# Masked copies of keys and queries for the score maxima, moved from GpSimd to ScalarE in a cross-attention and feed-forward kernel

**Profiler page.** How to read it: one execution, slowest core, us unless ns; L and a number is a source line. 1 busy time by engine, 2 the same in 40 slices (tenths; PEclk the granted TensorE clock), 3 DMA queues, 4 the chain that set the end, 5 groups by cost and what they waited for, 6 DMA issues and landing times.

```text
span 616.6 us, 14596 instructions
## 1 busy us (share of the span) xinstructions
PE 532.1 (86%) x5918; PEld 467.3 (76%) x5918; DVE 421.2 (68%) x1086; ACT 196.4 (32%) x381; POOL 148.3 (24%) x114
## 2 busy tenths in 40 slices
PE   3687789798989899798989898889989898878965
PEld 3687678677978788687977797678978797657855
DVE  3953857758685768578686868477777768686643
ACT  1432344224422343143423442054313342322211
POOL 0504410407040512215040604033040604050010
PEclk9858899889998899998999899898999899997896
DMA  6720002001000200102000200110000000000000
GB/s 207 263 69 1 1 2 70 2 1 69 3 2 36 69 3 2 38 1 70 2 9 28 70 2 1 38 36 35 3 35 1 2 2 1 37 1 1 1 36 34
DMA packets 12637, 19.74 MB, mean 32 GB/s; under 512 B 3540, under 2 KB 3540, under 8 KB 12568
## 3 DMA queue, kind: packets, MB, share of 16 engines
q1 hardware_dynamic: 9928, 13.52, 6.4%
q10 hardware_dynamic: 2640, 5.24, 2.3%
HBM read 14.57 MB, written 4.19 MB: 30 GB/s over the span
## 4 chain that ended last, share of the span: by engine, by line
PE 68%; DVE 14%; issue 9%; ACT 6%; DMA 1%; POOL 0%; DVEq 0%; SPq 0%; ACTq 0%; POOLq 0%
PE fill L1011 37%; PE s_exp L1172 9%; PE o_ps L1111 7%; PE s_exp L1171 3%; PE turn L1158 2%; ACT prob L610 2%; DVE top L906 2%; ACT xn L541 2%; PE turn L1117 2%; PE s_max L1127 1%; PE fill L1086 1%; DVE actT_lo L710 1%; DVE shift L919 1%; DVE qk_masked L745 1%; PE s_exp L1011 1%
## 5 line engine op out<-in xcount | busy, mean ns | idle before, releaser
L610 ACT ACTIVATE prob<-s_exp 128x1024 f32<-128x1024 f32 x64 | 65.7, 1027 | 166.1 <-PE s_exp L1172 165.8
L436 POOL TENSOR_TENSOR k_top<-qk,chan_mask 128x1024 fp32r<-128x1024 f32 x32 | 65.8, 2056 | 210.2 <-ACT qk L519 176.4
L906 DVE TENSOR_REDUCE top<-s_max 128x16 f32<-128x1024 f32 x64 | 78.0, 1220 | 35.3 <-PE s_max L1127 30.5
L1172 PE MATMUL s_exp<-qk_masked 64*128 64x128 f32 x1024 | 94.4, 303 | 0.0
L1172 PEld LDWEIGHTS s_exp<-qk_masked 64*128 64x128 f32 x1024 | 81.1, 193 | 1.1
L1111 PEld LDWEIGHTS o_ps<-v_blk,prob 128*64 128x64 f32 x2048 | 66.1, 140 | 18.2 <-issue 9.6
L1111 PE MATMUL o_ps<-v_blk,prob 128*64 128x18 f32 x2048 | 72.4, 214 | 4.7 <-ACT prob L610 4.6
L475 POOL TENSOR_TENSOR x_y<-x_y,bf_row 128x512 f32<-128x512 f32 x16 | 20.0, 1269 | 212.7 <-DVE x_y L806 212.7
L1171 PE MATMUL s_exp<-shift,pick 64*128 64x128 bf16 x512 | 59.2, 221 | 5.9 <-DVE shift L919 5.8
L519 ACT ACTIVATE qk<-fill,bqk 128x256 f32<-128x256 f32 x64 | 28.6, 473 | 101.1 <-PE fill L1011 101.1
L743 DVE TENSOR_TENSOR qk_masked<-qk,chan_mask 128x1024 f32<-128x1024 f32 x32 | 48.4, 1512 | 11.4 <-ACT qk L519 11.4
(11 more groups left out here) (182 smaller groups left out, 1238.8 us busy)
## 6 DMA issues: line engine op xcount, KB each, us to landing
x_in<-in_x_dram SPq DMA_DIRECT2D x8, 512.0 KB, 3.6
c_in<-in_ctx_dram SPq DMA_DIRECT2D x8, 512.0 KB, 3.8
out_dram<-x_y SPq DMA_DIRECT2D x7, 512.0 KB, 2.8
qk<-in_L_xattn_Wk_dram ACTq DMA_DIRECT2D x1, 1024.0 KB, 5.6
qk_masked<-in_L_xattn_Wq_dram ACTq DMA_DIRECT2D x1, 1024.0 KB, 6.2
v_blk<-in_L_xattn_Wv_dram ACTq DMA_DIRECT2D x1, 1024.0 KB, 9.1
xbo_pair<-in_L_xattn_Wo_dram ACTq DMA_DIRECT2D x1, 1024.0 KB, 11.6
x_y<-in_L_ffn_W_dram ACTq DMA_DIRECT2D x1, 1024.0 KB, 14.1
```

The lines of the kernel that those rows point to most:

```text
L436: nc.gpsimd.tensor_tensor(k_top[b % 2][:], k_sb[par][:, :, toks].unsqueeze(2).broadcast_to([P, KC, M, S]), chan_mask[:].unsqueeze(1).unsqu ...
L610: nc.scalar.activation(prob[:].rearrange("p a b c n -> p (a b c n)"), s_exp[:].rearrange("p a b c n -> p (a b c n)"), ACT.Exp, scale=SCALE)\
L906: nc.vector.tensor_reduce(top[:, :, 0:2 * M], s_max[:].rearrange("p r k m s -> p r (k m) s"), AX.X, ALU.max)\
L1172: last = mm(dst, k_chan[b % 2][rows, kb, 2 * mp:2 * mp + 2].rearrange("p m s -> p (m s)"), q_par[b % 2][rows, kb].rearrange("p a s -> p (a ...
```

**Starting point.**

| what | value |
|---|---|
| median of 3 runs | 615.74 us (614.88 to 619.2) |
| profiled execution, own time | 618.47 us |
| its span | 616.6 us |
| mean granted clock of TensorE | 0.938 |
| busy: TensorE / VectorE / ScalarE / GpSimd | 86% / 68% / 32% / 24% |
| chain that ended last: TensorE / VectorE / ScalarE / GpSimd | 68% / 14% / 6% / 0% |
| `k_top` on GpSimd (L436), 128x1024 | 32 times, mean 2056 ns |
| `q_top` on GpSimd (L441), 128x512 | 32 times, mean 1186 ns |
| exact masked keys on VectorE (L743), 128x1024 | 32 times, shortest 1192, median 1216, longest 2126 ns |
| exact masked queries on VectorE (L745), 128x512 | 32 times, shortest 678, median 685, longest 2380 ns |

**Task.**

```python
# x, ctx: (32, 64, 512); 16 heads, 4 channels m, 8 values d per head and channel
def xattn(q, k, v):                       # q = layernorm(x), k = v = ctx
    qh, kh, vh = (interfere(proj(t, W, b)) for t, W, b in ((q, Wq, bq), (k, Wk, bk), (v, Wv, bv)))
    scores = einsum('bhqdm,bhkdm->bhqkm', qh, kh) / sqrt(dk)
    out = einsum('bhqkm,bhkdm->bhqdm', softmax(scores, axis=3), vh)
    return merge(out) @ Wo.T + bo
x = x + xattn(layernorm(x), ctx, ctx)
x = x + ffn(layernorm(x))                 # x @ W.T + b, and a low-rank term whose rank a gate picks
```

**Modification.** ScalarE makes `k_top` and `q_top` in place of GpSimd: a tensor_tensor of GpSimd with a broadcast mask becomes one activation for each mask column, with the column as its per-partition scale, four for the keys and two for the queries. Two of the keys' copies come after the first half's exponential, two between the fills of the second half, the queries' two before its exponential. GpSimd keeps the additions of `make_xbo` and of `y`.

```diff
-            def round_k(b, par):
-                toks = slice(b * S, (b + 1) * S)
-                nc.gpsimd.tensor_tensor(k_top[b % 2][:], k_sb[par][:, :, toks].unsqueeze(2).broadcast_to([P, KC, M, S]),
-                                        chan_mask[:].unsqueeze(1).unsqueeze(3).broadcast_to([P, KC, M, S]), ALU.mult)
-
-            def round_q(b, par):
-                toks = slice(b * S, (b + 1) * S)
-                nc.gpsimd.tensor_tensor(q_top[b % 2][:], q_sb[par][:, :, toks].unsqueeze(2).broadcast_to([P, KC, 2, S]),
-                                        par_mask[:].unsqueeze(1).unsqueeze(3).broadcast_to([P, KC, 2, S]), ALU.mult)\
-                    .then_inc(rounded, 1)
...
-                if it is not AFTER:
-                    for b in (2, 3):
-                        pool.wait_ge(scores_done, g * UG + 2 * (b - 1))
-                        round_qk(b, it.parity)
-                if it.prep:
-                    for bank, count in it.last_drained(QK):
-                        pool.wait_ge(bank_drained[bank], count)
-                    pool.wait_ge(scores_done, g * UG + 2 * (BG - 1))
-                    round_qk(0, 1 - it.parity)
...
+            def round_k(b, par, ms):
+
+                toks = slice(b * S, (b + 1) * S)
+                for m in ms:
+                    nc.scalar.activation(k_top[b % 2][:, :, m, :], k_sb[par][:, :, toks], ACT.Copy, scale=chan_mask[:, m:m + 1])
+
+            def round_q(b, par):
+
+                toks = slice(b * S, (b + 1) * S)
+                for a in range(2):
+                    last = nc.scalar.activation(q_top[b % 2][:, :, a, :], q_sb[par][:, :, toks], ACT.Copy,
+                                                scale=par_mask[:, a:a + 1])
+                last.then_inc(rounded, 1)
+
+            act.wait_ge(mask_made, 3)
+            for bank, count in BEFORE.last_drained(QK):
+                act.wait_ge(bank_drained[bank], count)
+            round_k(0, 0, range(M))
+            round_q(0, 0)
...
-                    for name in it.slots[0][u] + it.slots[1][u]:
+                    b, half = u // 2, u % 2
+                    coming, par = (b + 1) % BG, it.parity if b < BG - 1 else 1 - it.parity
+                    wanted, late = b < BG - 1 or it.prep, it is ZERO and b == BG - 1
+                    for name in it.slots[0][u]:
                         do_fill(it, name)
+                    if wanted and half == 1:
+                        if late:
+                            act.wait_ge(scores_done, g * UG + 2 * b)
+                            for bank, count in it.last_drained(QK):
+                                act.wait_ge(bank_drained[bank], count)
+                            round_k(coming, par, range(2))
+                        round_k(coming, par, range(2, M))
+                    for name in it.slots[1][u]:
+                        do_fill(it, name)
+                    if wanted and half == 1:
+                        round_q(coming, par)
                     act.wait_ge(shifted_done, g * UG + (u + 1))
                     nc.scalar.activation(prob[:].rearrange("p a b c n -> p (a b c n)"),
                                          s_exp[:].rearrange("p a b c n -> p (a b c n)"), ACT.Exp, scale=SCALE)\
...
                         turn_out(g * UG + u, pu % 2, pu // 2)
+                    if wanted and half == 0 and not late:
+
+                        if b > 0 or not (isinstance(g, int) and g == 0):
+                            act.wait_ge(scores_done, g * UG + 2 * b)
+                        if b == BG - 1:
+                            for bank, count in it.last_drained(QK):
+                                act.wait_ge(bank_drained[bank], count)
+                        round_k(coming, par, range(2))
```

More of the change, by code:

```diff
@@ L431, in make_xbo @@
                 last.then_inc(xbo_made, 1)
-            def round_k(b, par):
-                toks = slice(b * S, (b + 1) * S)
-                nc.gpsimd.tensor_tensor(k_top[b % 2][:], k_sb[par][:, :, toks].unsqueeze(2).broadcast_to([P, KC, M, S]),
-                                        chan_mask[:].unsqueeze(1).unsqueeze(3).broadcast_to([P, KC, M, S]), ALU.mult)
-            def round_q(b, par):
-                toks = slice(b * S, (b + 1) * S)
-                nc.gpsimd.tensor_tensor(q_top[b % 2][:], q_sb[par][:, :, toks].unsqueeze(2).broadcast_to([P, KC, 2, S]),
-                                        par_mask[:].unsqueeze(1).unsqueeze(3).broadcast_to([P, KC, 2, S]), ALU.mult)\
-                    .then_inc(rounded, 1)
-            def round_qk(b, par):
-                round_k(b, par)
-                round_q(b, par)
             permute_wo(pool, nc.gpsimd, 1).then_inc(wo_permuted, 1)
@@ L455, in _ @@
             make_xbo(0, 0)
-            pool.wait_ge(mask_made, 3)
-            for fills, step in ((QK[2:], round_k), (QK[:2], round_q)):
-                for bank, count in BEFORE.last_drained(fills):
-                    pool.wait_ge(bank_drained[bank], count)
-                step(0, 0)
             def iteration(it):
                 g = it.g
-                if it is not AFTER:
-                    if not (isinstance(g, int) and g == 0):
-                        pool.wait_ge(scores_done, g * UG)
-                    round_qk(1, it.parity)
                 if it.post:
```

**Forecast.** The prediction took TensorE, busy 86% of the span, to bound the kernel. It summed 615.7 - 8 + 12 + 2 to about 621 us, then took 619 us since part of each delay may find slack, range 611 to 627.

**Effect.** New time over old: 1.0093, so slower.

The kernel with the change took 624.41 us (median of 20 runs, 616.61 to 627.71) against 616.16 us before (median of 20 runs, 613.31 to 619.29): ratio 1.0093, 95% interval 1.0065 to 1.012. The ratio leaves out runs over 1.5% above the fastest of their kernel, so it is lower than that of the medians, 1.0134. Not only the median rose: the times spread over 11 us where they spread over 6.

The account below looks back on a forecast made before the run.

Parts of the forecast that it names:

- the likeliest case: Whole kernel: time within 1% of the time before, chance 0.47, against 0.2 for faster and 0.33 for slower by over 1%.
- The gain at a group's end: End of each usual group: TensorE's 1.17 us wait for VectorE should go; 7.9 us in the run, nearly all saved.
- The delays by ScalarE's order: Fourth unit, later in it, and sixth unit: about 0.8, 0.5 and 0.65 us; 1.95 us per usual group, 12 us.
- The step that failed: Fourth unit: two mask copies go ahead of the split of the queries' input, adding about 0.8 us per usual group.
- The start: Start of the kernel: ScalarE makes all six copies after the last projection, adding about 2 us.

**Why the prediction was right in its waits and too low in its time.**

The main cause of the measured loss: on ScalarE, two keys' copies stand ahead of the split of the queries' input (into a high and a low part, which TensorE's projection needs) in the fourth of the eight units of a group. TensorE waits 1.31 us there instead of 0.53, and behind the longer wait its granted clock falls to 0.50 for about 3.4 us. That step, from one exponential to the next, goes from 7.75 to 10.09 us. With the copies of that unit alone moved behind the split the kernel took 609.71 us instead of 624.41.

- The forecast was 619 us, with 611 to 627 as its range; 624.41 us lies in it. That it would be near the time before was the likeliest case; by the ratio, 1.0093, it stayed just within 1%, by the medians, 8.25 us apart, it was 1.3% slower. The terms, 8 us less, 12 and 2 more, give 621.7 us, not the 621 that was written; 619 was taken because part of the delays might find slack, and they found none.
- The gain at a group's end, where GpSimd's copies beside VectorE's masks made TensorE wait: forecast 8 us, measured 7.1 us less waiting (7.9 to 0.8), and 1.25 us in the eighth unit's step. With ScalarE making only a group's first two items, whose copies GpSimd had made at the end of the group before, and GpSimd the others, the kernel took 607.96 us: the gain is real and comes from GpSimd's silence at that place. The Trainium skill, "GPSIMD Engine Reference", section 8. Key points, says that GpSimd shares its SBUF interfaces with VectorE and contends with instructions that have two SBUF inputs; the trace agrees, since the masks, which read two tensors from SBUF, took up to 2.38 us instead of 0.69, and a VectorE reduction from PSUM beside GpSimd's copies took its usual 1.23 us.
- The delays by ScalarE's order: forecast 0.8 us in the fourth unit, 0.5 us behind it for the rounded queries and 0.65 us in the sixth, in each usual group (the second to the seventh); measured 0.85 (the fourth unit's step where the clock held), 0.48 and 0.80. The places were right, and so nearly were the sizes.
- The step that failed was the price of the first of these: 0.8 us of waiting was taken as 0.8 us of time. It cost 2.3 us in five of six groups, since the clock fell behind it. With eight unused transposes put into that wait, and the wait as such left in, the kernel took 614.78 us, the time before, and the step was 8.59 us at a granted clock of 1.00: 1.5 us of 10.09 are the clock. Before the change no fourth unit of a usual group had such a fall behind its shorter wait, and behind the wait of 1.17 us at a group's end one of six did (9.81 us at a granted clock of 0.83, where 8.28 is usual), so the rows then read hardly showed it. The trace of before did show it at another place: behind the third unit's wait of 1.9 us the clock fell to 0.50 in five of six usual groups, whose step there took 10.6 us; the group that kept its clock took 9.13. The Trainium skill, "TensorE: Matmul & The Clock Gate", section What's actually happening, puts it as "the default state is throttled, and activity releases the throttle"; the trace agrees in that work put into the wait kept the clock at 1.00.
- Two smaller terms were mis-sized. The start, forecast at 2 us more, shows a wait of 3.5 us for the rounded queries instead of 3.2. And the end of the first group was left out of the sum: its step fell from 15.35 to 10.14 us, because there too GpSimd's copies ran beside VectorE's masks, with a wait of 3.3 us and a lower clock behind it. The longer step is seen in one profile of the kernel before alone; the profiles of the five kernels without GpSimd's copies there have 10.13 or 10.14 us.
- Added up over the six usual groups, the steps of the two profiles cost 12.1 us in the fourth unit, of which 7.5 are the clock, 2.9 in the fifth and 4.7 in the sixth, and win 9.2 in the eighth; the end of the first group wins 5.2. So it is partly luck that the time lay in the range: without this last gain, which nobody had counted, it would be near 629.6 us (an estimate, 624.41 and 5.2), outside it.
- That 76.5 us of busy time came to ScalarE (196.4 to 272.9 us; forecast 77) was itself harmless: with all keys' copies behind the fills, and the same number of copies on it, the kernel took 606.14 us beside 615.64 for the kernel before, 1.5% less.

Left open: why one of the six fourth units kept its clock after the same wait of 1.31 us. The 11 us over which the times of the changed kernel spread go with the clock (616.61 us at a mean granted clock of 0.939, 627.71 at 0.918), but no profile shows which units lost it in the other runs. The same fall behind the third unit's wait, which stands before and after alike, was not taken up.

**What to carry to other kernels.**

Work that moves to an engine with idle time is priced by what it now stands ahead of in that engine's order, not by the engine's busy share: by the medians the same copies made the kernel 1.3% slower ahead of a split that TensorE waits for, and 1.5% faster behind it. A wait of TensorE can cost more than its own length (here 0.78 us more of it cost 2.3 us); look at the granted clock of the products that follow it, and if it fell, fill the wait or shorten it. And where two engines slow each other, only the place where a third one waits for the result is worth clearing: half of this move, the two items of four whose copies had stretched VectorE's masks there, took the kernel to 607.96 us, the whole move with its copies behind the splits to 606.14.

**What was not expected of the hardware.**

A wait of 1.31 us on TensorE was followed in five groups of six, within 1.2 us after it had started again, by a stretch of about 3.4 us at a granted clock of 0.50 although TensorE was busy without a gap by then; this cost 1.5 us over the same products at 1.00. Eight transposes whose result nobody reads, 1.04 us in each of six groups, took 9.6 us off the median (624.41 to 614.78), more than the whole change had put on. ScalarE's masked copies, which read SBUF and write it, left VectorE's masks beside them at 1.23 and 0.68 us at the kernel's start; GpSimd's, elsewhere, had stretched the shorter of the two to 2.38; and where a mask and GpSimd's copy began together, it was the copy that took longer, 2.43 us instead of 1.90.
